# Dividing one q product around the last product with v, in the steps on two key blocks

### What does this kernel compute?

```python
q = (hidden_states @ Wq.T)            # 2 x 1024 tokens, 32 heads of 128
q = q * cos + rotate_half(q) * sin
scores = einsum('bhqd,bhkd->bhqk', q, k) / sqrt(128)   # 8 key heads, each for 4 q heads
attn = softmax(where(causal, scores, -1e9))
out = einsum('bhqk,bhkd->bhqd', attn, v)
x = x + out @ Wo.T + ffn(xn)          # ffn: silu(gate) * up, then down
```

### Which lines change?

In a step whose unit `k-1` has two key blocks, the order of the products was S0, T0, W, S1, S2, T1, PV0, S3, PV1, Q. It is now S0, T0, W, S1, S2, T1, PV0, S3, QF, PV1, Q: `QF` is the first 6 of the 12 matmuls of the q product (k = 0 and 1), `Q` the last 6 (k = 2 and 3). The waits that stood ahead of the whole product stand ahead of `QF`. This holds once in each batch, 16 times in all, for the units n = 7, 15, ... 127; every other step keeps its order. The count of matmuls is the same.

```diff
                 step.append((at, 2 if at >= len(tiles) else 0, order, (kind, n, j)))
+                if kind == "Q" and blocks == 2:
+                    step.append((len(tiles) - 0.6, 0, order, ("QF", n, j)))
...
 def product_needs(kind, n, j, tiles):
-    if kind == "Q":
+    if kind in ("QF", "Q"):
         return [("dve", "Q", n - 1, 0)] if n >= AHEAD else []
...
+def q_part(kind, n):
+
+    divided = n >= AHEAD + EARLY and key_blocks(n - AHEAD - 1) == 2
+    return (0, KC // 2) if kind == "QF" else (KC // 2 if divided else 0, KC)
+
+
 def product_cost(kind, n, j):
     if kind == "S":
         return max(3 * key_blocks(n) * P * 0.00045, 0.33)
-    return {"Q": 2.72, "T": 0.44, "PV": 0.72, "W": 2.72}[kind]
+    if kind in ("QF", "Q"):
+        part = q_part(kind, n)
+        return (part[1] - part[0]) * 0.68
+    return {"T": 0.44, "PV": 0.72, "W": 2.72}[kind]
...
             for kind, n, j in PRODUCTS:
                 e, i = unit_kv(n), unit_block(n)
-                if kind == "Q":
+                if kind in ("QF", "Q"):
                     x = n // AHEAD % 2
-                    if n % BATCH in (0, AHEAD):
-                        pe.wait_ge(x_ready[x], (n // BATCH + 1) * 16)
...
+                    part = q_part(kind, n)
+                    w_q = opening_wq[:, n - 2] if n in (2, 3) else wq[:, n % 2]
+                    if part[0] == 0:
+                        if n % BATCH in (0, AHEAD):
+                            pe.wait_ge(x_ready[x], (n // BATCH + 1) * 16)
+                        if n in (2, 3):
+                            pe.wait_ge(opening_loaded, 64)
+                        else:
+                            pe.wait_ge(wq_loaded[n % 2], n // 2 * 16 + 16)
+                        if n >= AHEAD:
+                            pe.wait_ge(q_read, n if n >= AHEAD + EARLY else n - AHEAD + 1)
                     bank = query_bank(n)
-                    for k in range(KC):
+                    for k in range(*part):
                         for m, (w, p) in enumerate(PASSES):
                             mm = nc.tensor.matmul(bank[:], w_q[:, w, k], x2T[:, x, p, k],
                                                   start=(k == 0 and m == 0),
                                                   stop=(k == KC - 1 and m == len(PASSES) - 1))
-                    mm.then_inc(q_done, 1)
+                    if kind == "Q":
+                        mm.then_inc(q_done, 1)
```

### What does the profiler show before the change?

How to read it: one execution, slowest core, us unless ns; L and a number is a source line. 1 busy time by engine, 2 the same in 40 slices (tenths; PEclk the granted TensorE clock), 3 DMA queues, 4 the chain that set the end, 5 groups by cost and what they waited for, 6 DMA issues and landing times.

```text
span 2369.2 us, 33501 instructions
## 1 busy us (share of the span) xinstructions
PE 2320.2 (98%) x11776; PEld 1957.9 (83%) x11776; DVE 1484.6 (63%) x3630; ACT 1132.6 (48%) x2219; POOL 949.7 (40%) x803
## 2 busy tenths in 40 slices
PE   7999999998999999999999999999999999999998
PEld 6888888876888888888888888888888888888877
DVE  5453444435666676767676667667666767676765
ACT  3534535254444454545454445445444545454544
POOL 3010010103545454545454554545454545454543
PEclk9999999999999999999999999999999999999999
DMA  6766767787131313131312243221313131313010
GB/s 241 263 242 208 283 225 273 266 317 274 36 107 38 113 37 107 36 116 41 111 46 98 81 160 100 97 98 46 107 42 111 37 107 36 116 41 111 28 54 19
DMA packets 107814, 288.43 MB, mean 122 GB/s; under 512 B 8832, under 2 KB 41600, under 8 KB 96640
## 3 DMA queue, kind: packets, MB, share of 16 engines
q1 hardware_dynamic: 105536, 282.10, 34.9%
q10 hardware_dynamic: 2112, 4.19, 0.5%
HBM read 202.38 MB, written 83.89 MB: 121 GB/s over the span
## 4 chain that ended last, share of the span: by engine, by line
PE 83%; DMA 5%; DVE 4%; issue 3%; ACT 3%; POOL 1%; DVEq 0%; POOLq 0%; ACTq 0%; SPq 0%
PE ob L1140 16%; PE scores L1114 16%; PE qb L1095 14%; PE ob L1155 13%; PE ptb L1126 10%; PE ring L864 6%; PE ring L881 4%; DMA ff_raw<-in_ffw 4%; PE down L890 2%; PE ring L916 2%; DVE pT L1056 1%; ACT ff_w L650 1%; ACT pT L1013 1%; ACT long_prob L998 0%; DVE q_sin L1051 0%
## 5 line engine op out<-in xcount | busy, mean ns | idle before, releaser
L1013 ACT ACTIVATE pT<-ptb 128x512 fp32r<-128x512 f32 x576 | 335.0, 594 | 506.7 <-PE ptb L1126 504.2
L1140 PE MATMUL ob<-pT,v_sb 128*128 128x512 f32 x1728 | 476.4, 405 | 7.0 <-DVE pT L1056 7.0
L1056 DVE TENSOR_TENSOR pT<-ptb,pT 128x512 fp32r<-128x512 f32 x576 | 390.8, 688 | 96.3 <-ACT pT L1013 92.7
L984 POOL TENSOR_TENSOR q_cos<-q_cos,q_sin 128x512 f32<-128x512 f32 x125 | 161.7, 1294 | 543.8 <-DVE q_cos L1052 543.8
L978 POOL TENSOR_TENSOR long_prob<-long_prob,rinv 128x384 f32<-128x384 f32 (+3 forms) x256 | 304.3, 1201 | 172.1 <-DVE rinv L1074 172.1
L1095 PE MATMUL qb<-xT,wq 128*128 128x512 f32 x1488 | 358.2, 389 | 0.0
L978 POOL TENSOR_TENSOR short_prob<-short_prob,rinv 128x512 f32<-128x512 f32 (+3 forms) x256 | 278.2, 1094 | 189.5 <-DVE rinv L1074 186.7
L1140 PEld LDWEIGHTS ob<-pT,v_sb 128*128 128x128 f32 x1728 | 304.2, 188 | 59.5 <-DVE pT L1056 13.6
L1114 PE MATMUL scores<-kT,late_qT 128*128 128x384 f32 (+3 forms) x1536 | 343.6, 359 | 0.0
L1095 PEld LDWEIGHTS qb<-xT,wq 128*128 128x128 f32 x1488 | 279.3, 188 | 59.5
L998 ACT ACTIVATE long_prob<-long_prob,nmax 128x384 f32<-128x384 f32 (+3 forms) x256 | 205.3, 802 | 171.7 <-DVE nmax L1035 169.1
(11 more groups left out here) (98 smaller groups left out, 2988.2 us busy)
## 6 DMA issues: line engine op xcount, KB each, us to landing
wq<-w_parts SPq DMA_DIRECT2D x126, 512.0 KB, 3.8
w_parts<-stage SPq DMA_DIRECT2D x32, 1024.0 KB, 5.0
ff_raw<-in_ffw SPq DMA_DIRECT2D x56, 384.0 KB, 3.9
k_parts<-stage SPq DMA_DIRECT2D x128, 128.0 KB, 2.5
v_parts<-stage SPq DMA_DIRECT2D x32, 512.0 KB, 3.6
w_raw<-in_wqo SPq DMA_DIRECT2D x32, 512.0 KB, 6.0
kT<-k_parts SPq DMA_DIRECT2D x32, 512.0 KB, 6.0
v_sb<-v_parts SPq DMA_DIRECT2D x16, 1024.0 KB, 8.3
```

The lines of the kernel that those rows point to most:

```text
L984: nc.gpsimd.tensor_tensor(qc, qc, qs, ALU.add).then_inc(q_turned, 1)
L1013: nc.scalar.activation(pT[:, t % 4, HI], ptb[t % 2][:], ACT.Copy).then_inc(pT_hi, 1)
L1056: nc.vector.tensor_tensor(pT[:, t % 4, LO], ptb[t % 2][:], pT[:, t % 4, HI].bitcast(F32), ALU.subtract).then_inc(pT_split, 1)
L1140: mm = nc.tensor.matmul(ob[:], v_sb[e % 2][:, x, j], pT[:, t % 4, y], start=(j == 0 and (x, y) == (HI, HI)), stop=(is_last(kind, n, j) and ...
```

### What were the times without the change?

| | |
|---|---|
| median of 3 runs | 2371.19 us (2368.8 to 2373.54) |
| the profiled execution | 2370.99 us, its span 2369.2 us |
| mean granted clock of TensorE | 0.998 |
| PE busy | 2320.2 us (98%) |
| PEld (weight loads) busy | 1957.9 us (83%) |
| VectorE, ScalarE, GpSimd busy | 1484.6 us (63%), 1132.6 us (48%), 949.7 us (40%) |

### What was predicted before the run?

TensorE was taken to bound the kernel where the change acts; 16 waits of 0.41 to 0.44 us save 6.6 to 7.0 us, less under 1 us given back, giving 2365.0 us, range 2362.0 to 2370.5.

### Faster or slower?

About level: a run takes 0.44% less time than it did.

The change makes the kernel faster: 2359.94 us (median of 6 runs, 2357.65 to 2367.15) against 2371.56 us for the kernel before (6 runs, 2368.8 to 2373.54). The ratio, estimated from all twelve runs, is 0.9956, with a 95% interval of 0.9942 to 0.9969. So the gain is 10.4 us with an interval of 7.4 to 13.8 us; the two medians lie 11.6 us apart, inside it. The profiled execution took 2362.27 us, its span is 2360.5 us.

A forecast was written before the change was run, and what follows sets the result against it.

The forecast's parts named there:

- The direction and the mechanism: Ahead of the two-block unit's last product with v: six q matmuls fill TensorE's idle time wholly; 0.72 chance of over 0.2% faster.
- the worth of the wait: TensorE's idle time before PV1, once a batch: 0.41 to 0.44 us each, 6.6 to 7.0 us over 16.
- Six matmuls are more than the wait: Ahead of PV1: six q matmuls take about 1.36 us, more than the 0.41 to 0.44 us wait.
- The slack behind it: Between oT's low part, ending 2.30 us after PV1's start, and the output projection: 0.7 us of slack stay.
- What was allowed for giving back, under 1 us: VectorE's first product on qb, delaying the next step's fourth scores: 0.02 to 0.05 us a batch, under 1 us in all.
- Every risk that was priced in it: Strongest: VectorE takes q products some 0.7 us late, fourth scores wait, 16 steps lose 0.3 us net each, giving 2376 us.

### Why was the prediction wrong in size?

**The direction and the mechanism: right.** The prediction said that PE stands idle ahead of the last product with v of each two-block unit, held by VectorE's low part of the transposed tile, and that six q matmuls would fill that wait wholly without new work. In the trace after, PE's waits ahead of products with v are gone (5.7 us in 13 batches before). A kernel with only that wait taken away (its last product with v reads the first tile again), its q product whole and in its old place, took 2360.68 us, against 2359.94 us with the change and about 2371.6 us before. In both, the stretch from the fourth scores to the next unit's first scores is 3.75 us. So the main cause of the gain is that this wait is gone, 16 times, and nothing else about the dividing.

**The step that failed: the worth of the wait.** The prediction took 0.41 to 0.44 us a batch, 6.6 to 7.0 us in all, from the brackets of the timeline and the table of waits. It measured 0.65 us a batch, 10.5 us over the 16 steps: from the fourth scores to the next unit's first scores 4.41 us before and 3.75 us after. Idle time of PE is counted from the modelled end of the last matmul, and that end lies too late when the question is when the next could have started. The three score matmuls are shown with 0.45 us, but where nothing is waited for the next group starts 0.28 us after them. That hides 0.17 us of the wait. A further 0.05 us is that the last product with v (PV1) took 0.80 us from start to start behind the wait and 0.75 us with the wait taken away. 0.43 plus 0.17 plus 0.05 is the 0.65 us. The weight loads' rows of the trace before came nearer: they show 0.58 us a batch ahead of that product, and the prediction didn't use them.

The Trainium skill says of the tool, in "Perfetto Trace Analysis", section "Tensor Engine Instruction (MATMUL, LD_WEIGHTS)", that the profiler estimates the end of a matmul "rather than observing the systolic array drain". The traces agree, with 0.45 us shown for a group whose successor can start after 0.28 us. A sharper case is the kernel with only two q matmuls ahead of PV1. There PE's waits ahead of it are gone from the table, while PV1 still starts 0.88 us after the fourth scores, no earlier than before, and the weight loads still wait 0.35 us for the same tile. Each of these steps is 0.18 to 0.26 us longer than with six matmuls ahead, and the kernel took 2363.65 us, 3.7 us more.

**Six matmuls are more than the wait: right.** They take 1.43 us from start to start, the wait was 0.60 us. With two ahead PV1 was still held, and about 0.25 us of each step was lost.

**The slack behind it: right.** The prediction expected VectorE's low part of the output tile oT to end 2.30 us after PV1's start, in time for the output projection that reads it. It ended 2.20 us after PV1's start and 0.71 us before the projection began. With all twelve matmuls ahead of PV1 the projection waited 1.2 us in every batch and the kernel took 2380.13 us. By an estimate from that run's rows about half of this is the missing cover; the other half is that VectorE's order there had three q products ahead of the low part.

**What was allowed for giving back, under 1 us: not seen.** The prediction feared that VectorE's first product on the q bank qb would come late and delay the next step's fourth scores. The margin was as small as said, since that product came 0.04 us behind oT's low part. But it started 0.20 us after the end of the q product's turn, as before, and the weight loads' wait for the turned q stayed at 3.2 us in 13 waits. Nothing was lost there.

**The range: too narrow below.** It ended at 2362.0 us, and 2359.94 us lies 2.1 us under it. Every risk that was priced in it made the kernel slower; none allowed that the idle time was shown too small.

### What carries over to other kernels?

Price a wait of TensorE by the distance between starts: take the start of the work before it to the start of the held work, and subtract what the same group takes where it is followed at once. The bracket on PE's row was too small here, 0.43 of 0.65 us, and it was zero in a run where a wait was still there. The bracket on the weight loads' row (0.58 and 0.35 us in the same two cases) showed that there was one. Work that is moved ahead of a wait may have been the cover of another one behind it, and may change the order of the other engines, so divide it by what each side needs: six and six won 10.4 us here, all twelve ahead lost 9 us. One such wait still stands after the change: the third and fourth scores of the next step take 2.1 us from start to start, and took 1.84 us where the fourth didn't wait for the turned q, some 4 us over the 16 batches.

### What did the runs show of the hardware that wasn't expected?

A product with v (three matmuls) cost 0.80 us from start to start behind a wait, 0.75 us right behind three short score matmuls, and 0.68 us between q matmuls of 512 columns. In turn the six q matmuls right behind the short scores took 1.43 us, the six behind the product with v 1.36 us. So some 0.07 us stay with the first long group behind the short scores, in both kernels. Why isn't shown.

The granted clock fell to a mean of 0.66 for 5 us near the end of the profiled execution after the change, behind an idle time of 2.38 us, and cost 1.6 us on one output projection. The same idle time of 2.38 us stands at the same place in all five traces of this case. Behind it the clock fell in three: after the change, with two matmuls ahead (0.66 over 5 us) and with the wait taken away (0.67 over 5 us). It stayed at 1.00 before the change and with all twelve ahead, and before the change the same projection took 2.85 us. Why some were hit and others not stays open.
